# TensorE transposes replaced by crossbar DMA transposes in a four-layer hybrid kernel

**Profile.** The page is one execution under the profiler, slowest core; times in us unless marked ns, Lnnn a source line. Parts: engine busy times, 40 slices in busy tenths (PEclk is TensorE's granted clock), DMA queues, the critical chain, the costliest instruction groups (busy, mean ns, idle before and its releaser), DMA issues.

```text
span 4817.7 us, 58374 instructions; the slowest of 8 cores (4798.3 to 4817.7 us)
## 1 busy us (share of the span) xinstructions
PE 4166.8 (86%) x21180; PEld 1921.2 (40%) x21180; DVE 1743.5 (36%) x2759; ACT 967.7 (20%) x1234; POOL 167.3 (3%) x321
## 2 busy tenths in 40 slices
PE   2488888879999999659999999999866778999999
PEld 0144444434444444334444444444333333444444
DVE  3456555533333333320022223535443342322222
ACT  0122222222112213550000000000034331112220
POOL 0000000000000000000000001000000000000000
PEclk9998888879999999779999999999977889999999
DMA  2022222134444445454444446676745333444442
GB/s 72 24 79 99 75 77 95 58 72 105 115 116 109 107 108 144 147 155 79 75 75 75 75 75 131 157 177 156 176 131 125 95 99 91 116 119 117 113 117 79
DMA packets 218750, 506.91 MB, mean 105 GB/s; under 512 B 27079, under 2 KB 27208, under 8 KB 216296
## 3 DMA queue, kind: packets, MB, share of 16 engines
q0 software_dynamic: 44304, 159.67, 20.3%
q1 hardware_dynamic: 137304, 276.39, 18.0%
q10 hardware_dynamic: 36864, 67.13, 4.9%
HBM read 528.37 MB, written 134.36 MB: 138 GB/s over the span
## 4 chain that ended last, share of the span: by engine, by line
PE 75%; DVE 8%; DMA 6%; ACT 5%; issue 4%; ACTq 2%; SPq 1%; DVEq 0%; POOLq 0%
PE PB L1246 35%; PE PB L1305 16%; PE PB L1393 8%; PE PB L1208 8%; ACT lnb L658 3%; PE PB L1158 2%; DMA rq<-r_scr 2%; PE PB L1190 2%; DVE st L884 1%; DVE xb L913 1%; ACTq L649 1%; DMA rch<-r_scr 1%; PE PB L1234 1%; PE PB L1409 1%; DMA r_scr<-rch 1%
## 5 line engine op out<-in xcount | busy, mean ns | idle before, releaser
L1246 PE MATMUL PB<-ring,act 128*128 128x512 bf16 x8192 | 1856.3, 387 | 38.3 <-ACT osc L642 37.3
L1246 PEld LDWEIGHTS PB<-ring,act 128*128 128x128 bf16 x8192 | 803.1, 100 | 1034.7 <-issue 134.6
L1305 PE MATMUL PB<-act,wa 128*128 128x512 bf16 x3584 | 784.1, 381 | 3.7 <-DVE act L991 3.7
L1208 PE MATMUL PB<-ttoep,lnT 128*128 128x512 bf16 (+3 forms) x2304 | 540.3, 397 | 13.1 <-DVE xb L913 11.9
L979 DVE TENSOR_TENSOR PB<-PB,osc 128x512 f32<-128x512 f32 x256 | 179.1, 699 | 985.4 <-PE PB L1246 938.2
L1305 PEld LDWEIGHTS PB<-act,wa 128*128 128x128 bf16 x3584 | 351.9, 98 | 429.8 <-issue 10.5
L1393 PE MATMUL PB<-ring,act 128*128 128x512 bf16 x2048 | 461.5, 385 | 6.5 <-DVE rch L1068 6.4
L642 ACT CAST osc<-PB 128x512 bf16<-128x512 f32 x256 | 132.3, 600 | 1238.8 <-PE PB L1234 1237.6
L1158 PE MATMUL PB<-ident_sb,lnb 128*128 128x128 bf16 x2048 | 180.7, 250 | 219.8 <-DVE act L900 79.3
L1208 PEld LDWEIGHTS PB<-ttoep,lnT 128*128 128x128 bf16 x2304 | 234.8, 105 | 311.2 <-issue 111.9
L1393 PEld LDWEIGHTS PB<-ring,act 128*128 128x128 bf16 x2048 | 200.2, 99 | 245.6 <-issue 18.9
(11 more groups left out here) (160 smaller groups left out, 1765.9 us busy)
## 6 DMA issues: line engine op xcount, KB each, us to landing
rch<-r_scr SPq DMA_DIRECT2D x384, 256.0 KB, 3.7
ring<-wffn_pk POOLq DMA_DIRECT2D x128, 512.0 KB, 8.4
r_scr<-rch SPq DMA_DIRECT2D x256, 256.0 KB, 3.9
rq<-r_scr ACTq DMA_DIRECT2D x256, 256.0 KB, 3.0
wa<-wqkv_pk POOLq DMA_DIRECT2D x112, 512.0 KB, 5.5
xb<-x_in SPq DMA_DIRECT2D x16, 2048.0 KB, 8.1
r_scr<-xb SPq DMA_DIRECT2D x128, 256.0 KB, 2.0
ring<-wproj_pk POOLq DMA_DIRECT2D x64, 512.0 KB, 9.5
```

The lines of the kernel that those rows point to most:

```text
L1208: mm = e.matmul(bank[:, poff:poff + w], g.lnT[i % 2][:, J * 128:(J + 1) * 128], g.ttoep[:, roff:roff + w], start=(J == 0), stop=(J == 4 * ...
L1246: mm = e.matmul(PB[b][:], z[:, c * 128:(c + 1) * 128], g.ring[k][:, cc * 512:(cc + 1) * 512], start=(c == 0), stop=(c == CH - 1))
L1305: mm = e.matmul(PB[(2 * h + hp) % 6][:], g.wa[k][:, cc * 128:(cc + 1) * 128], mov, start=(c == 0), stop=(c == CH - 1))
```

**Old kernel.**

| what | value |
|---|---|
| device time, median of 2 runs | 4863.18 us (4819.37 to 4906.98) |
| time of the profiled execution | 4819.52 us |
| its span, slowest core (all: 4798.3 to 4817.7) | 4817.7 us |
| PE busy | 4166.8 us (86%) |
| PEld busy | 1921.2 us (40%) |
| VectorE (DVE) busy | 1743.5 us (36%) |
| ScalarE (ACT) busy | 967.7 us (20%) |
| mean granted TensorE clock, cores | 0.929 to 0.931 |
| chain that ended last, by engine | PE 75%; DVE 8%; DMA 6%; ACT 5%; issue 4%; ACTq 2%; SPq 1% |

**Task.**

```python
def conv(u):                      # along the 4096 hidden columns of each token
    K = s4_kernel(...)            # 4096 taps
    return irfft(rfft(u, n=2*L) * rfft(K, n=2*L), n=2*L)[..., :L] + D * u

def attn(tokens):                 # sequence axis has length 2: the [2, 8192, 4096] input
    q, k, v = heads(tokens @ weight_qkv.T)       # 32 query heads, 8 key/value heads
    return softmax(causal(q @ k.T * scale)) @ v @ weight_proj.T

def ffn(x):
    routing = softmax(x @ gate_w.T)              # 8 experts
    return x * (routing @ in_channel_scale) @ sign(weight).T * (routing @ out_channel_scale) + bias

x = x + conv(layernorm(x))
x = x + ffn(layernorm(x))
x = x + attn(layernorm(x))
x = x + ffn(layernorm(x))
```

**Change tried.** The transposes of TensorE and the copies of their results are gone. SyncE issues a crossbar DMA transpose for each half tile, 128 partitions by 2048 columns of `lnb`, straight into `lnT` or `act`, and one semaphore for each half (`s_tr`) releases both the readers and the next write of that half of `lnb`. The two PSUM banks freed join the convolution's three. In the tails rows are read back and normalised by 1024 columns through two buffers instead of by 512 through four. SyncE's queue is in order, so its transposes stand at fixed places between stores and loads.

```diff
@@ -26,9 +26,8 @@
 ATT_SCALE = float(1.0 / np.sqrt(128.0))
 HL = L // 4
 
-TA = (4, 5)
 LG = 6
-CONVB = (0, 1, 2)
+CONVB = (0, 1, 2, 4, 5)
 RING1_OFF, RINGP_OFF, RING2_OFF = 0, 1, 7
 BORD = (3, 0, 1, 2)
 CORD = (7, 6, 0, 1, 2, 3, 4, 5)
@@ -143,8 +142,8 @@
     g.ring = [at(f"ring{k}", R + 4096 * k, [128, 2048], BF16) for k in range(RING)]
     g.rch = [at(f"rch{k}", R + 40960 + 2048 * k, [128, 512], F32) for k in range(4)]
     g.osc = [at(f"osc{k}", R + 49152 + 1024 * k, [128, 512], BF16) for k in range(8)]
-    g.rq1 = [at(f"rq1_{k}", R + 4096 * 4 + 2048 * k, [128, 512], F32) for k in range(4)]
-    g.rq2 = [at(f"rq2_{k}", R + 4096 * 5 + 2048 * k, [128, 512], F32) for k in range(4)]
+    g.rq1 = [at(f"rq1_{k}", R + 4096 * (4 + k), [128, 1024], F32) for k in range(2)]
+    g.rq2 = [at(f"rq2_{k}", R + 4096 * (5 + k), [128, 1024], F32) for k in range(2)]
     g.wa = [at(f"wa{k}", R + 4096 * s, [128, 2048], BF16) for k, s in enumerate((6, 7, 8, 9, 0))]
     piece = [R + 4096 * (kv + 1) for kv in range(5)] + [Q + 5120, R + 40960, R + 40960 + 4096]
     g.dkT = [at(f"dkT{kv}", piece[kv], [128, 1024], BF16) for kv in range(8)]
...
@@ -267,6 +265,12 @@
 
 def ln2_event(i):
     return 31 if i == 15 else 2 * i + 2
+
+
+def rows_to_columns(g, dst, h):
+
+    return (dst[:, h * 2048:(h + 1) * 2048].rearrange("p (c t) -> p c t", t=128),
+            g.lnb[:, h * 2048:(h + 1) * 2048])
 
 
 def ffn_units(k):
@@ -317,6 +321,11 @@
 
 def region2(j):
     return 2 * j + 1 if j < 8 else 2 * (j - 8)
+
+
+def second_end(j):
+
+    return 247 + 2 * ((12 + 10 * j) // 16)
 
 
 def r_index(M):
@@ -399,8 +408,21 @@
     e.dma_start(out=g.hank.ap()[:, 0:D].rearrange("q (d f) -> q d f", d=CH),
                 in_=bass.AP(g.kpad, 0, [[1, 128], [128, CH], [1, 128]])).then_inc(g.k_hank, 16)
 
+    def transpose_x(v, dst):
+        for h in range(2):
+            e.wait_ge(g.s_ln, 2 * v + h + 1)
+            to, rows = rows_to_columns(g, dst, h)
+            e.dma_start_transpose(out=to, in_=rows).then_inc(g.s_tr[h], 16)
+
+    transpose_x(0, g.lnT[0])
+    transpose_x(1, g.lnT[1])
     for i in range(NI):
         for og in range(NOG):
+            if i >= 1 and og == 1:
+                transpose_x(ln2_event(i - 1), g.act[i - 1])
+            if 1 <= i < 15 and og == 4:
+                e.wait_ge(g.s_cv, 8 * i)
+                transpose_x(ln1_event(i + 1), g.lnT[(i + 1) % 2])
             e.wait_ge(g.s_re, 8 * i + og + 1)
             e.dma_start(out=g.r_scr.ap()[i, og], in_=g.xb[xbuf(i)][:, og * 512:(og + 1) * 512]
                         ).then_inc(g.s_rs[xbuf(i)], 16)
@@ -408,6 +430,8 @@
                 e.wait_ge(g.s_rs[xbuf(i - 1)], 128 * ((i - 1) // 3 + 1))
                 e.wait_ge(g.s_ln, 2 * (ln2_event(i - 1) + 1))
                 load_x(i + 2)
+    e.wait_ge(g.s_rs[2], 128 * 5)
+    transpose_x(31, g.act[15])
 
     def load_r(M):
         og, i = r_index(M)
@@ -415,6 +439,12 @@
 
     def slot_stored(M):
         e.wait_ge(g.s_st[M % 4], 16 * (M // 4 + 1))
+
+    def transpose_r(v, ready, count, dst):
+        for h in range(2):
+            e.wait_ge(ready, count + 2 * h + 2)
+            to, rows = rows_to_columns(g, dst, h)
+            e.dma_start_transpose(out=to, in_=rows).then_inc(g.s_tr[h], 16)
 
     e.wait_ge(g.s_cv, 128)
     for M in range(4):
@@ -432,6 +462,10 @@
             if M + 3 < 16:
                 e.wait_ge(g.s_rs[xbuf(M + 3)], 128 * ((M + 3) // 3 + 1))
             load_r(M + 3)
+        if M >= 115:
+            transpose_r(32 + M - 115, g.s_lq1, 4 * (M - 115), g.act[M - 115])
+    for i in (13, 14, 15):
+        transpose_r(32 + i, g.s_lq1, 4 * i, g.act[i])
     for M in range(124, 128):
         slot_stored(M)
     e.wait_ge(g.s_bn, 128)
@@ -447,6 +481,9 @@
             slot_stored(M - 1)
             e.wait_ge(g.s_bn, M)
             load_r(M + 3)
+        for j in range(NI):
+            if second_end(j) == M:
+                transpose_r(48 + j, g.s_lq2, 4 * j, g.act[region2(j)])
     slot_stored(255)
     e.wait_ge(g.s_bn, 256)
     load_r(259)
...
@@ -582,7 +622,7 @@
     def normalise_x(i, o, src, v):
         for h in range(2):
             if v:
-                e.wait_ge(g.s_tp, 4 * (v - 1) + 2 * h + 2)
+                e.wait_ge(g.s_tr[h], 16 * v)
             cols = slice(h * 2048, (h + 1) * 2048)
             e.activation(g.lnb[:, cols], g.xb[xbuf(i)][:, cols], AF.Identity,
                          bias=src[:, o + 4:o + 5], scale=src[:, o + 3:o + 4]).then_inc(g.s_ln, 1)
@@ -594,10 +634,6 @@
     def ln2(i):
         rstd(g.s_var2, i + 1, 8 * i, g.lnst, None)
         normalise_x(i, 8 * i, g.lnst, ln2_event(i))
-
-    def evict_t(v, b, dst):
-        e.wait_ge(g.s_tp, 4 * v + b + 1)
-        e.copy(dst[:, b * 1024:(b + 1) * 1024], bfv(g, TA[1], 0, 1024)).then_inc(g.s_te[1], 1)
 
     def route_exp(kk):
         e.wait_ge(g.s_nm, kk + 1)
@@ -611,25 +647,14 @@
         e.copy(g.routT[i][:], bfv(g, LG, 512, 128)).then_inc(g.s_rT, 1)
 
     ln1(0)
-    for b in (1, 3):
-        evict_t(0, b, g.lnT[0])
     for i in range(NI):
         if i >= 1:
             ln2(i - 1)
-            if i - 1 >= 14:
-                e.wait_ge(g.s_rs[2], 128 * 5)
-            for b in (1, 3):
-                evict_t(ln2_event(i - 1), b, g.act[i - 1])
         if i < 15:
             ln1(i + 1)
         if i >= 1:
             route_exp(i - 1)
             route_copy(i - 1, i - 1)
-        if i < 15:
-            if i >= 1:
-                e.wait_ge(g.s_cv, 8 * i)
-            for b in (1, 3):
-                evict_t(ln1_event(i + 1), b, g.lnT[(i + 1) % 2])
     ln2(15)
 
     def sign(n, off, sems):
@@ -642,30 +667,31 @@
         e.copy(g.osc[b][:], PB[b][:]).then_inc(g.s_oe, 1)
 
     def load_rq(q, ph, rq, sems):
-        idx, c = divmod(q, 8)
+        idx, c = divmod(q, 4)
         i = idx if ph == 0 else (2 * idx if idx < 8 else 2 * (idx - 8) + 1)
-        M = store_index(ph, c, i)
-        e.wait_ge(g.s_st[M % 4], 16 * (M // 4 + 1))
-        e.dma_start(out=rq[q % 4][:], in_=g.r_scr.ap()[i, c]).then_inc(sems[q % 4], 16)
+        for og in (2 * c, 2 * c + 1):
+            M = store_index(ph, og, i)
+            e.wait_ge(g.s_st[M % 4], 16 * (M // 4 + 1))
+        e.dma_start(out=rq[q % 2][:].rearrange("t (a f) -> t a f", a=2),
+                    in_=bass.AP(g.r_scr, (i * 8 + 2 * c) * 65536, [[512, 128], [65536, 2], [1, 512]])
+                    ).then_inc(sems[q % 2], 16)
 
     def normalise_r(idx, ph, v, rq, sems, done):
         o = 8 * idx
-        for c in range(8):
-            q = 8 * idx + c
+        for c in range(4):
+            q = 4 * idx + c
             if c % 2 == 0:
-                e.wait_ge(g.s_tp, 4 * (v - 1) + c // 2 + 1)
-            e.wait_ge(sems[q % 4], 16 * (q // 4 + 1))
-            e.activation(g.lnb[:, c * 512:(c + 1) * 512], rq[q % 4][:], AF.Identity,
+                e.wait_ge(g.s_tr[c // 2], 16 * v)
+            e.wait_ge(sems[q % 2], 16 * (q // 2 + 1))
+            e.activation(g.lnb[:, c * 1024:(c + 1) * 1024], rq[q % 2][:], AF.Identity,
                          bias=g.lnst[:, o + 4:o + 5], scale=g.lnst[:, o + 3:o + 4]).then_inc(done, 1)
-            if q + 4 < 128:
+            if q + 2 < 64:
                 e.wait_ge(done, q + 1)
-                load_rq(q + 4, ph, rq, sems)
+                load_rq(q + 2, ph, rq, sems)
 
     def tail_ln(i):
         rstd(g.s_var3, i + 1, 8 * i, g.lnst, None)
         normalise_r(i, 0, 32 + i, g.rq1, g.s_rq1, g.s_lq1)
-        for b in (1, 3):
-            evict_t(32 + i, b, g.act[i])
 
     U = ffn_units(1)
     for gr in range(8):
...
@@ -939,29 +957,14 @@
         e.tensor_mul(z[:, cols], z[:, cols], PB[bank][:]).then_inc(g.s_im, 1)
 
     x_stats(0, 0, 8)
-    for b in (0, 2):
-        evict_t(0, b, g.lnT[0])
     x_stats(1, 0, 8)
     for i in range(NI):
         for og in range(NOG):
             conv_epilogue(i, og)
             if og in (2, 3) and 1 <= i < 15:
                 x_stats(i + 1, 4 * (og - 2), 4 * (og - 1))
-            if i >= 1:
-                z = g.act[i - 1]
-                if og == 3:
-                    if i - 1 >= 14:
-                        e.wait_ge(g.s_rs[2], 128 * 5)
-                    evict_t(ln2_event(i - 1), 0, z)
-                if og == 4:
-                    evict_t(ln2_event(i - 1), 2, z)
-                if og == 5:
-                    route_max(i - 1)
-            if og == 6 and i < 15:
-                if i >= 1:
-                    e.wait_ge(g.s_cv, 8 * i)
-                for b in (0, 2):
-                    evict_t(ln1_event(i + 1), b, g.lnT[(i + 1) % 2])
+            if i >= 1 and og == 5:
+                route_max(i - 1)
             if og >= 4 and i >= 2:
                 for gi in (2 * og - 8, 2 * og - 7):
                     in_scale(i - 2, g.act[i - 2], gi, in_bank(i - 2, gi))
...
@@ -996,27 +996,24 @@
         if n == 0:
             for gi in range(8):
                 in_scale(14, g.act[14], gi, 7)
-            for b in (0, 2):
-                evict_t(31, b, g.act[15])
```

(99 more changed lines are left out.)

**Forecast.** TensorE was taken as the bound almost everywhere. From 4820 us, 160 for the convolution stage and 40 for the first tail were taken off, zero for the second, and 20 added for stalls: 4640 us, range 4490 to 5000.

**Effect.** Change in run time: -3.4%.

The changed kernel takes 4660.6 us (median of 11 runs, lowest 4640.8) beside 4820.3 us before (10 runs of that call): the ratio is 0.9662, with a 95% interval of 0.9645 to 0.9679, so 3.4% faster. (A few executions on all eight cores run several per cent longer with a lower clock on one die; the ratios here and the times given for the experiments leave them out.) The forecast was 4640 us.

A forecast was written before the change was run, and what follows sets the result against it.

The forecast's parts named there:

- The stage: Convolution stage: of at most 198 us on TensorE that can go, 160 us were expected to go.
- The half of that sum that was TensorE's work: Convolution stage: half of the 180.7 us of transposes, 90 us, leaves TensorE, which sets the end.
- The waits: Convolution stage: TensorE's waits for the two engines that empty the transpose banks, 76.8 + 31.6 = 108 us, can go.
- Five banks: Convolution stage: with five banks and no eviction in the in-order queues, most of 198 us goes; no size of their own.
- First tail: Normalised rows feeding the attention: 40 us won, as the new wait for the single lnb gives back most of the evictions' cost.
- Second tail: Zero: some 45 us of removed transposes offset by logits waiting for a transfer issued after the previous unit's store.
- 20 us of stalls: Allowance of 20 us given back in the sum for stalls that could not be placed.
- Both transfers of a tile covered: Convolution stage: some 30 us of matmuls precede the logits and the next rows come at tile end, hiding both transfers.
- The transfer's price: Crossbar transposes, shown by no row: estimated 5 to 9 us per 512 KB half, 12 to 16 us per pair.
- The way to a slower kernel: Halves of 15 us or more: SyncE's queue +190 us, tails +240, ending near 5250 us; slower was given 0.27.

**Why the prediction of the time was right, and which of its steps were not.**

The main cause, shown: in the kernel before, TensorE's transposes went through two PSUM banks that VectorE and ScalarE emptied at fixed places in their in-order queues, and TensorE, also in order, could not pass a batch whose bank was still full. In a kernel that keeps the crossbar transposes, and where TensorE transposes constant data that nobody reads beside them, adding only these copies and waits takes the convolution stage from 626 to 807 us; the kernel before has 803 and the changed one 625. That is the whole of the 179 us that the stage gained. Two parts make it up: stops, as TensorE is idle 97 us more, and a slower clock, as the same 2304 convolution matmuls take 540 instead of 476 us. Whether copies at other places in the two queues would have saved it without any DMA was not tried.

- **The stage right, its size partly by luck.** 160 us were forecast for the convolution stage, from 90 us of transposes (half of all; the stage holds 960 of the 2048, 76 us) and 108 us of waits ahead of them; 179 us came (804.0 to 625.0 us). Two errors in that sum, the next two points, nearly cancel.
- **The half of that sum that was TensorE's work: wrong.** The step was that TensorE sets the end and its removed work therefore counts. With as many transposes put back on TensorE, without waits or copies, the stage of a kernel with three PSUM banks grew by 11 us only (615 to 626). TensorE was idle 142 of 803 us before, which fits: its work was not what the stage was short of.
- **The waits: right in kind, too small in size.** The two rows of waits ahead of the transposes showed 108 us before. The idle time that went is 60 us net, as others (41.5 us for VectorE's scaling of the rows, 17.6 for one late transfer) took their place. What the prediction left out is the clock: after a stop the same matmuls run slower. The 2304 convolution matmuls took 540.3 us at a mean granted clock of 0.85 in the kernel before, 493.9 at 0.91 in the changed one, and 475.8 at 0.97 where transposes of constant data filled the gaps; the levels behind the mean are 2.4 and 1.2 GHz. This term, 46 us between before and after, stood in for the work that was counted wrongly. The Trainium skill, page "TensorE: Matmul & The Clock Gate", section "HAM oscillation — how this bites in real kernels", describes a loop that waits in every pass and so pays the slow clock in every pass; this trace agrees (16 transposes in 1.87 us after a stop of 5.4 us, in 1.06 before it).
- **Five banks: no gain.** They were named as one of the reasons. With the convolution put back to three banks the stage takes 615 us instead of 625.
- **First tail, 40 us expected: 24 measured.** The 24 us are the whole middle part, from the first feed-forward layer to the attention matmuls. New waits give back most, as forecast, and the single buffer of rows was named for it. A part of what is given back has another cause, the load on the DMA engines, busy 0.97 of the time from 1700 to 1950 us: with plain DMA copies in the tails the middle part is 20 to 25 us shorter again. What the single buffer costs was not tried.
- **Second tail, zero and 20 us of stalls: 48 us lost.** With the change made in the convolution stage alone the last part takes 1848 us, with all of it 1906. Two more kernels with the tails of the full change, on the same chip as the 1848, have 1875 and 1895, so the loss is 27 to 58 us. Logits that wait for a late transfer were foreseen; that a transfer which needs 6.1 us at the median takes up to 36.6 us while weights are loaded was not. Plain copies of the same bytes bring the part to 1849 us.
- **Both transfers of a tile covered: right but for the last tile.** No tile in the middle of the convolution stage waits for one. In the last tile, where the weight loads of the next layer begin, a half took 25.9 us to land and TensorE stood 17.6 us.
- **The transfer's price: nearly right.** 5 to 9 us were estimated for half a tile; the medians are 4.6 us into `lnT` and 6.1 us into `act`, the least 4.3. The way to a slower kernel, a half of 15 us and more, came about only for single transfers. Its price does not follow from its own figures: 60 us against 53 over 16 tiles is 112 us, where it takes 190, and 30 us for each of 16 tiles is 480 us in one tail, where it takes 240. The Trainium skill, page "DMA: Bandwidth & Descriptors", section "Latency and other measured facts", gives 261 GB/s for a DMA transpose whose middle dimension is not contiguous, by estimate 2 us for 512 KB; here none lands in under 4.3 us, so the measurement decides.

Two errors in the convolution stage, work counted that was worth 11 us and a clock term left out, are of opposite sign. And the 19 us by which the stage did better than forecast make up for a part of the 44 us by which the two tails did worse (20 us won were forecast for them with the stalls, 24 lost). So the total (4640 forecast, 4660.6 measured) looks better than its terms, and that is luck.

**What to carry to other kernels.**

When work of an engine is removed, ask first whether that engine was short of time or was stopped: here the 76 us of transposes in the convolution stage were worth 11 us when put back alone, and the stops at the copies of their results, with the slower clock after them, the rest of 179 us. A helper chain that goes from one in-order engine through another and back costs the queueing ahead of it in both (ten us of VectorE's work for a 0.69 us copy), which the wait rows show only in part. Moving it to the DMA engines pays where these have room (the convolution stage had a DMA share of 0.25), and less where weights and residuals already load them (0.53 to 0.59 in the first tail before the change, 0.97 after it). The change made in the convolution stage alone took 4618 to 4621 us, beside 4630 to 4637 on the same chip for the kernel that also uses the crossbar in its tails, with three banks.

**What the hardware showed that was not expected.**

- A crossbar transpose loads the DMA engines more than a copy of the same bytes: the share of 16 engines' time of SyncE's queue is 28.6% of 4668.6 us with 128 of them and 25.3% of 4572.8 us with 64 of them made plain copies, 178 us for 64 half tiles, or 2.8 us each on top of the copy (2.2 if the three-bank kernel, 28.0% of 4635.1 us, is taken instead). Its least time to landing is 4.3 us, a plain copy's is 2.9 us.
- Work added to TensorE can cost almost nothing: with 61 us of transposes of constant data the granted clock of the stage was 0.97 instead of 0.94 and its length 11 us more.
- Five PSUM banks instead of three made the stage 9 us longer on every core, at a clock of 0.91 instead of 0.94. The traces show the lower clock; its cause stays open.
